# Layer 0's softmax maxima from block-diagonal queries in the context stage; attention by pairs of heads; layer 0's sums on VectorE

## What was changed

- Layer 0's maxima for all four blocks are found in the context stage. The queries of 4 heads are laid in a block-diagonal tile of 128 rows, 30 queries of each head, 120 columns; one matmul of 128 rows x 120 x 512 keys gives the scores of 4 heads, with keys along the free axis. K0's high part stays in SBUF for it. 144 such matmuls go in 72 pairs into one pair of banks; VectorE reduces each pair. Half of them stand in the V0/K0 groups, half in the K1/V1 groups. A turn and small transfers bring the maxima to the queries' row.
- Both attentions work by pairs of heads: two matmuls of scores fill a pair of banks and one exponential reads both. Probability buffers go from 4 to 6.
- Layer 0's sums are added by VectorE, not GpSimd, and fewer key tiles are summed by matmuls.
- Layer 1's maxima have queries on partitions and keys as columns too (90 x 512), reduced straight from the banks, with no fold or turn.
- Layer 0 has 8 key slots, not 10, 6 of them loaded early.

```diff
+        self.HALF = KB * 2 * NMT // 2
+        self.tops_at = {}
+        for b in range(1, self.NB):
+            for r in range(2 * NMT // 2):
+                self.tops_at.setdefault(at((self.V0, b, 0)) + min(r, 7), []).append((b - 1) * NMT + r)
+        self.SECOND_AT, self.TOPS_END = at((self.K1, 1, 3)), len(self.groups) - 4
+        begin = at((self.K1, 2, 2))
+        for r in range(self.HALF):
+            self.tops_at.setdefault(begin + r * (self.TOPS_END - begin) // self.HALF, []).append(self.HALF + r)
...
+            self.k_high = c.sb("k_high", [P, KC, NK], F32R)
+            self.q_laid = c.sb("q_laid", [P, 2, NMT, P // HD0 * MT], F32R)
...
-            self.first_banks = [c.bank(f"first{i}") for i in range(2)]
+            self.top_banks = c.bank("tops", 2)[:, :].rearrange("p (n t) -> p n t", n=2)
...
+            for i, k in enumerate(self.tops_at.get(j, [])):
+                if i == 1:
                     low_group(j - 1)
+                dve.wait_ge(self.tops_full, k + 1)
+                half, b, gl, i0 = next(self.top_products(k))
+                columns = self.part[:, half, b, gl * NMT + i0:gl * NMT + i0 + 2]
+                dve.tensor_reduce(columns, self.top_banks[0:P // HD0 * MT, :, :], AX.X, ALU.max).then_inc(self.tops_free, 1)
...
+        def top_pair(k):
+            wait(pe, self.tops_free, k)
...
+            for s, (half, b, gl, i) in enumerate(self.top_products(k)):
+                g = 2 * half + gl
...
+                ins = pe.matmul(self.top_banks[0:P // HD0 * MT, s, :], self.q_laid[:, gl, i, :],
+                                self.k_high[:, g, b * TB:(b + 1) * TB], start=True, stop=True)
+            ins.then_inc(self.tops_full, 1)
...
-               pe_units=((4, 8, 12), (1, 3, 5, 7, 9, 11, 13, 14, 15)),
-               lag=1, values_after=(2, 3), steps_from=(2, 0))
+               pe_units=((9, 13), (9, 13, 14, 15)), lag=2, values_after=(0, 0), steps_from=(2, 0),
+               buffers=6, slots=8, early=6, sums_by_vector=True)
...
-               pe_units=((), (1, 3, 5, 7, 9, 11, 13, 15)),
-               lag=2, values_after=(0, 1), steps_from=(2, 0))
+               pe_units=((9, 13), (9, 11, 13, 15)), lag=2, values_after=(0, 0), steps_from=(2, 0),
+               buffers=6, slots=6, early=3, sums_by_vector=False)
...
-                for h in range(NH):
-                    act.wait_ge(self.scores_ready, NH * U + h + 1)
...
-                    act.activation(self.probs[:, U % self.NBUF, h * TQ:(h + 1) * TQ], self.scores_bank(NH * U + h), ACT.Exp, scale=layer.scale).then_inc(self.probs_ready, 1)
+                for pair in range(NP):
+                    X = NP * U + pair
+                    act.wait_ge(self.scores_ready, X + 1)
...
+                    act.activation(out, ring[X % len(ring)][:, :, 0:TQ], ACT.Exp, scale=layer.scale).then_inc(self.probs_ready, 1)
...
+        if kind == "max":
+            dve.wait_ge(self.small_full, at + 1)
...
+            dve.tensor_reduce(part, banks[0:MQ, :, :], AX.X, ALU.max).then_inc(self.small_free, 1)
...
+                if self.layer.sums_by_vector and u in self.POOLED[n]:
+                    self.add_up(dve, n, u)
```

More of the change, by code:

```diff
@@ L33 @@
 BEFORE = NBEFORE * FRESH
+MT = 30
+NMT = TQ // MT
 TB = 512
@@ L315, in tiles_before, with top_products, high_of, lay_queries @@
         return sum(self.tiles(i)[0] for i in range(b))
[L317 to L321, removed]
+    def top_products(self, k):
+        half, r = divmod(k, self.HALF)
+        for s in (2 * r, 2 * r + 1):
+            yield half, s // (2 * NMT), s // NMT % 2, s % NMT
+    def high_of(self, j):
+        n, b, m = self.groups[j]
+        size = TQ if b == 0 else TB
+        if n == self.K0:
+            return self.k_high[:, m, (b - 1) * TB:b * TB]
+        return self.out_hi[:, self.nth(j) % self.COLS, 0:size]
+    def lay_queries(self, sp, half):
+        q = self.out[self.Q][0]
+        for gl in range(2):
+            for h in range(P // HD0):
+                rows = slice(h * HD0, (h + 1) * HD0)
+                sp.dma_start(self.q_laid[rows, gl, :, h * MT:(h + 1) * MT].bitcast(F32),
+                             q[rows, 2 * half + gl, :].rearrange("p (i j) -> p i j", j=MT)).then_inc(self.laid, 16)
     def cols_in_dram(self, eng, j):
@@ L653, in tensor @@
             step = 0
-            firsts = self.first_steps(j)
+            tops = self.tops_at.get(j, [])
             for kc in range(KC):
-                for x in firsts[kc:kc + 1]:
-                    self.first.product(pe, 0, x, self.first_banks)
+                if kc % 2 == 0:
+                    for k in tops[kc // 2:kc // 2 + 1]:
+                        top_pair(k)
                 if self.is_rows(j):
@@ L720, in __init__ @@
         self.HD = layer.hd
[L723 to L729, removed]
+        self.NP = NH // 2
+        self.steps = [("max", pair, t, c) for pair in range(self.NP) for t in range(NQT) for c in range(KB)] + [("shift", 0, 0, 0)]
         self.USES = len(self.steps)
@@ L742, in __init__ @@
         WIDTH = self.WIDTH = NH * TQ
+        self.NBUF = layer.buffers
         self.pe_units = [layer.pe_units[n == KC - 1] for n in range(KC)]
@@ L801, in __init__ @@
             self.end = c.top
[L802 to L804 removed]
+            self.pairs = [c.bank(f"pair{i}", 2)[:, :].rearrange("p (n t) -> p n t", n=2) for i in range(self.PAIRS)]
             self.outs, self.sum_ps = c.bank("outs"), c.bank("sum_ps")
@@ L818, in slot @@
         return (g * self.NH + h) % self.NSLOT
[L820 to L851, removed]
-    def pooled_upto(self, n, u):
-        n, u = (n, u) if u >= 0 else (n - 1, u + KT)
-        return self.added[n] + max(1, self.POOLED[n].index(u)) if n >= 0 and u in self.POOLED[n] else 0
     def first_here(self, before):
@@ L862, in straight, with block_steps, ring, step_banks @@
         return before is None and not self.first_elsewhere
+    def block_steps(self, n, u, before):
+        if n == KC - 1 or not self.first_here(before):
+            return []
+        return list(range(self.upto[n][u], self.upto[n][u + 1])) + ([self.USES - 1] if u == self.SHIFT_UNIT else [])
+    def ring(self, before):
+        return self.pairs[:-1] if self.first_here(before) else self.pairs
+    def step_banks(self, at):
+        return self.pairs[at % self.PAIRS] if at < self.USES else self.pairs[-1]
+    def pooled_upto(self, n, u):
+        n, u = (n, u) if u >= 0 else (n - 1, u + KT)
+        return self.added[n] + max(1, self.POOLED[n].index(u)) if n >= 0 and u in self.POOLED[n] else 0
     def load_keys(self, sp, heads):
@@ L957, in scalar @@
     def scalar(self, act, before=None):
-        NH, layer = self.NH, self.layer
+        NP, layer = self.NP, self.layer
         def keep_outs(n):
@@ L1040, in product @@
-    def product(self, pe, g, x, banks, before=None):
-        kind, h, kt = self.steps[x]
-        at = self.USES * g + x
-        bank = banks[at % len(banks)]
-        wait(pe, self.small_free, at - len(banks) + 1)
-        if kind == "max":
-            if kt == 0:
-                pe.wait_ge(self.k_loaded[self.slot(g, h)], 16 * self.NKP * ((g * self.NH + h) // self.NSLOT + 1))
-                if h == 0:
-                    pe.wait_ge(self.q_loaded[g], self.NQP * self.NH if g == 0 and self.straight(before) else 16 * self.NQP)
-            rows = self.layer.max_rows
-            ins = pe.matmul(bank[:, 0:TQ], self.k_st[self.slot(g, h)][0][0:rows, kt * P:(kt + 1) * P],
-                            self.q_st[g][0][0:rows, h, :], start=True, stop=True)
-        elif kind == "turn":
-            pe.wait_ge(self.small_free, self.USES * g + self.steps.index(("max", h, KT - 1)) + 1)
-            for t in range(NQT):
-                ins = pe.transpose(bank[0:MQ, t * P:(t + 1) * P], self.fold_sb[:, h, t * MQ:(t + 1) * MQ], self.K.ident[:, :])
-        else:
-            pe.wait_ge(self.small_free, at)
-            ins = pe.transpose(bank[0:self.NH * NQT, 0:MQ], self.top_sb[:, :], self.K.ident[0:MQ, 0:MQ])
@@ new lines, in gpsimd, with fold @@
+                if not self.layer.sums_by_vector and u in self.POOLED[n]:
+                    self.add_up(pool, n, u)
+    def fold(self, dve, g, x):
+        kind, pair, t, c = self.steps[x]
+        at = self.USES * g + x
+        banks = self.step_banks(at)
+        if kind == "max":
+            dve.wait_ge(self.small_full, at + 1)
+            if x == 0:
+                wait(dve, self.topped, g)
+            part = self.part_sb[:, :, c].rearrange("q (h t) -> q h t", t=NQT)[:, 2 * pair:2 * pair + 2, t]
+            dve.tensor_reduce(part, banks[0:MQ, :, :], AX.X, ALU.max).then_inc(self.small_free, 1)
+            return
+        dve.wait_ge(self.small_free, at)
+        dve.tensor_reduce(self.top_sb[:, :], self.part_sb[:, :, :], AX.X, ALU.max).then_inc(self.topped, 1)
+        dve.wait_ge(self.small_full, at + 1)
+        if g:
+            dve.wait_ge(self.shift_loaded[g - 1], 16)
```

(75 more changed lines are left out.)

209 lines of the change are left out of this document (110 added, 99 removed).

## The program it belongs to

```python
# layer 0: 16 heads of 32, layer 1: 8 heads of 64; q (1024 x 512), k and v (2048 x 512) per batch
attn = jnp.einsum('bhqd,bhkd->bhqk', q, k) * scale
attn = jax.nn.softmax(attn, axis=-1)
out = jnp.einsum('bhqk,bhkd->bhqd', attn, v)
# layer 0: x = q_x + out @ Wo.T + bo;  x = x + silu(x @ W1.T + b1) @ W2.T + b2
# layer 1: x = x + mha(norm(x), norm(ctx));  x = x + states(scan over tokens) @ Cmat + mod
```

## Baseline

| what | us |
|---|---|
| time, median of 3 | 658.87 (656.64 to 658.89) |
| span of the profiled execution, slowest core | 657.8 (cores: 646.6 to 657.8) |
| TensorE busy | 572.6 (87%) |
| VectorE busy | 332.2 (50%) |
| GpSimd busy | 284.3 (43%) |
| ScalarE busy | 258.6 (39%) |
| chain that ended last: TensorE, DMA, VectorE | 71%, 9%, 9% |

### Profiler output for the unedited kernel

How to read it: one execution, slowest core, us unless ns; L and a number is a source line. 1 busy time by engine, 2 the same in 40 slices (tenths; PEclk the granted TensorE clock), 3 DMA queues, 4 the chain that set the end, 5 groups by cost and what they waited for, 6 DMA issues and landing times.

```text
span 657.8 us, 10168 instructions; the slowest of 8 cores (646.6 to 657.8 us)
## 1 busy us (share of the span) xinstructions
PE 572.6 (87%) x3583; PEld 441.8 (67%) x3583; DVE 332.2 (50%) x731; ACT 258.6 (39%) x639; POOL 284.3 (43%) x201
## 2 busy tenths in 40 slices
PE   1799999997999969999999998899788999999653
PEld 1678778886888846667665568898645676667532
DVE  4762453313665007758688363474453565752402
ACT  3333423312211225556566746552103454453240
POOL 1563050120051015688787824562143877862210
PEclk9899999997999988999999998988857999999855
DMA  8548546596899353064340306789188593100001
GB/s 232 145 144 234 182 150 204 173 235 224 225 270 226 110 133 73 1 146 113 86 140 2 129 1 174 251 191 226 57 218 182 113 202 127 58 3 0 10 0 38
DMA packets 49397, 89.26 MB, mean 136 GB/s; under 512 B 4847, under 2 KB 25455, under 8 KB 45181
## 3 DMA queue, kind: packets, MB, share of 16 engines
q1 hardware_dynamic: 49341, 88.55, 49.2%
HBM read 60.58 MB, written 27.93 MB: 135 GB/s over the span
## 4 chain that ended last, share of the span: by engine, by line
PE 71%; DMA 9%; DVE 9%; ACT 3%; issue 3%; POOL 2%; SPq 1%; POOLq 1%; DVEq 0%; ACTq 0%
PE ctx_acc L666 22%; PE att_outs L1125 11%; PE att_scores L1171 10%; PE att_small L1053 9%; DMA ffn_raw<-w2T 2%; PE ffn_y L1436 2%; DMA ctx_x_in<-ctx 2%; PE recur_z L1892 2%; PE ffn_z L1423 2%; POOL ffn_w_lo L1321 2%; PE out_acc L1228 2%; PE att_small L1171 1%; DMA ctx_w_raw<-wq0T 1%; DMA k_lo<-ctx_out_lo 1%; PE ctx_turned L631 1%
## 5 line engine op out<-in xcount | busy, mean ns | idle before, releaser
L1016 POOL TENSOR_TENSOR att_sums<-att_sums,att_probs 128x540 f32<-128x540 f32 (+1 forms) x86 | 160.5, 1867 | 50.0 <-ACT att_probs L986 44.7
L986 ACT ACTIVATE att_probs<-att_scores 128x270 f32<-128x270 f32 x347 | 123.7, 400 | 99.0 <-PE att_scores L1171 95.7
L1031 DVE TENSOR_TENSOR att_fold<-att_fold,att_small 128x270 f32<-128x270 f32 x300 | 110.5, 429 | 45.2 <-PE att_small L1053 45.1
L1171 PE MATMUL att_scores<-att_q_stack,att_k_stack 97*128 97x270 f32 (+1 forms) x463 | 112.3, 308 | 4.7 <-DMA att_q_stack<-att_top_row 2.3
L1053 PE MATMUL att_small<-att_q_stack,att_k_stack 96*128 96x270 f32 (+1 forms) x320 | 102.9, 364 | 11.2 <-DMA att_q_stack<-q_lo 4.5
L1053 PEld LDWEIGHTS att_small<-att_q_stack,att_k_stack 96*128 96x128 f32 (+1 forms) x320 | 61.6, 199 | 46.3 <-DVE att_fold L1031 18.1
L1171 PEld LDWEIGHTS att_scores<-att_q_stack,att_k_stack 97*128 97x128 f32 (+1 forms) x463 | 78.7, 194 | 17.1 <-issue 7.9
L1125 PE MATMUL att_outs<-att_probs,att_v 128*32 128x270 f32 (+1 forms) x768 | 75.6, 407 | 0.0
L666 PE MATMUL ctx_acc<-ctx_x_hi,ctx_w_hi 128*128 128x512 f32 x128 | 51.5, 402 | 4.5 <-DVE ctx_out_lo L525 4.5
L666 PE MATMUL ctx_acc<-ctx_w_hi,ctx_x_hi 128*128 128x512 f32 x128 | 51.6, 403 | 2.6 <-DVE ctx_out_lo L525 2.6
L604 ACT ACTIVATE ctx_out_hi<-ctx_acc,kept_bias 128x512 fp32r<-128x512 f32 x32 | 21.8, 689 | 78.4 <-PE ctx_acc L666 62.4
(11 more groups left out here) (235 smaller groups left out, 1002.0 us busy)
## 6 DMA issues: line engine op xcount, KB each, us to landing
k_hi<-ctx_out_hi SPq DMA_DIRECT2D x32, 256.0 KB, 2.6
k_lo<-ctx_out_lo SPq DMA_DIRECT2D x32, 256.0 KB, 2.8
v<-ctx_out_rows SPq DMA_DIRECT2D x32, 256.0 KB, 3.4
att_k_stack<-k_hi SPq DMA_DIRECT2D x32, 256.0 KB, 6.3
att_v<-v SPq DMA_DIRECT2D x8, 1024.0 KB, 9.4
att_k_stack<-k_hi SPq DMA_DIRECT2D x16, 512.0 KB, 10.9
ctx_x_in<-ctx SPq DMA_DIRECT2D x4, 1024.0 KB, 7.2
att_k_stack<-k_lo SPq DMA_DIRECT2D x16, 256.0 KB, 5.8
```

The costliest lines, as they stand in the source:

```text
L986: act.activation(self.probs[:, U % self.NBUF, h * TQ:(h + 1) * TQ], self.scores_bank(NH * U + h), ACT.Exp, scale=layer.scale).then_inc(sel ...
L1016: pool.tensor_tensor(acc, old, self.probs[:, (KT * n + u) % self.NBUF, :], ALU.add).then_inc(self.pooled, 1)
L1031: dve.tensor_tensor(fold, fold, bank[:, 0:TQ], ALU.max).then_inc(self.small_free, 1)
L1171: ins = pe.matmul(self.scores_bank(X), k_st[s][0:rows, u * P:(u + 1) * P], q_st[s][0:rows, h, :], start=(s == 0), stop=(s == len(layer.sta ...
```

## Expected

The prediction took TensorE to set the time where the change acts. From 658.9 us: context +31, attention start -4, attention 0 -48, attention 1 0, feed-forward +1, sum 639; it predicted 638 us, 8 times in 10 between 620 and 654.

## On the chip

Change in run time: +5.4%.

The changed kernel takes 692.97 us (median; 692.17 to 694.67), against 657.91 us for the kernel before on the same chip: a ratio of 1.0537, 95% interval 1.0511 to 1.0562, slower by 35 us. The profiled execution's span was 690.5 us.

The account below looks back on a forecast made before the run.

Parts of the forecast that it names:

- 144 products, 33 us: Context: layer 0's maxima become 144 matmuls of 512 columns at 0.228 us each, adding 33 us of TensorE time.
- 8 us for TensorE's waits: Context: TensorE waits 8 us for VectorE's reductions, some 1.4 us for each of 72, to free the one pair of banks.
- Block 0's maxima leave, -10 us: Context: block 0's 64 products of 270 columns and their turns leave it, saving about 10 us.
- -4 us at the attention's start: Start of the attention: the load of queries that held it for up to 5.8 us is needed later, saving 4 us.
- Attention 0, "-48 us": Layer 0's attention: three blocks at 21.5 us and the last at 27 us, 91.5 against 140 us, saving 48 us.
- Attention 1, "0": Layer 1's attention: fewer but wider maxima, wider exponentials and nearly the same sums, so no change in time.
- The strongest way to the slower side: Context reductions queue behind VectorE's other work (+35 us more), and VectorE's sums hold the attention at 28 us a block: 676 us.

## Review

### Why the prediction was wrong

Forecast were 638 us (620 to 654), measured 693. The main cause: the maxima of layer 0, moved into the context stage, cost 69 us there together with a reordering of VectorE's work that came with them, not the 41 that the forecast gave them (33 for the products, 8 for the waits). The reordering: VectorE computes the low part of each group's result, after which the group's accumulator bank is free, one group later than before. With the maxima left out and the low part put back in its own turn, the rest of the change took 0.949 of the time before, 33.5 us less. From there the steps add up, in ratios of 657.9 us:

| step | ratio after it | us |
|---|---|---|
| everything but layer 0's maxima, low parts in their own turn | 0.9490 | -34 |
| low part of a group computed one group later | 0.9677 | +12 |
| 144 products, laid queries loaded, no reductions | 1.0222 | +36 |
| 72 reductions that TensorE waits for | 1.0537 | +21 |

The intervals of the first three ratios are 0.9443 to 0.9537, 0.9546 to 0.9808 and 1.0120 to 1.0325, and the first comes from another measurement than the next two, so the three costs are known to 7 to 11 us each. Single traces divide the context alike: on cores 4 to 7 its last group came, on average, at 224, 236, 276 and 290 us in the four kernels, steps of 12, 40 and 14 us.

The context is half of the miss. By stages, the context grew by 58 us where 31 were forecast; attention 0 with its start shrank by 40 where 52 were forecast; attention 1 grew by 12 where nothing was.

Point by point:

- **"144 products, 33 us": right.** In clean stretches a pair of them lengthens a group from 2.81 to 3.27 us, and 72 x 0.46 = 33 us. **The load of the laid queries had no term:** TensorE stood 7.1 us for them and then ran at a granted clock of 0.5, the 1.2 GHz level, for several us. The first V0 group, ahead of which that stop falls, came at 61.7 to 64.9 us on the eight cores, and at 52.0 to 55.3 with the maxima left out.
- **"8 us for TensorE's waits": the step that failed.** It was worked out from how long a reduction takes (1.4 us; measured 1.22) against the room in a group. What stands in front of a reduction in VectorE's order was left out, and most of it is a wait. VectorE takes its instructions in their order, and when it stood 7.55 us for the load of the next tokens, the reduction behind it freed the banks late and TensorE stood 6.7 us. The Trainium skill, "PSUM — Partial Sum Buffer", section "Engine vs sequencer instructions", calls VectorE's queue strictly first in, first out; the trace agrees, with the reduction at 88.25 us only after the statistics at 85.58. With a wait of 4.17 us for the same load the kernel before stopped TensorE for 1.05 us, because the low part that it needed next had been taken ahead of the wait. The reductions cost 21 us, the low part's delay 12. With the load issued one group earlier and the statistics behind the reductions 12 us came back. VectorE's work counts as well: at one place in the context a reduction stood behind a 2.73 us split of weights, TensorE stopped for 2.3 us, and this stop stayed when the load was moved.
- **The delay of the low part was overlooked.** The diff's core had the call for the group before; in the kernel before it stood there only for the groups with block 0's maxima, and the forecast took it for the same work at the same place. It puts the freeing of an accumulator bank behind VectorE's waits for tokens: without any maxima in the kernel TensorE stopped for 4.8 to 6.4 us at the first of them, and on the slowest core for 4.07 us at the second, with the clock at half after it.
- **The clock was left out.** The long stops cost more than their length: after 6.7 us without work, a matmul of 512 columns came every 0.43 us in place of 0.23 for nearly the whole next group. The granted clock from 24 to 160 us is 0.86, in 24 to 140 us of the kernel before it was 0.99. The Trainium skill, "TensorE: Matmul & The Clock Gate", part 1 on the clock gate, says that an idle TensorE is put to 1.2 GHz and a busy one to 2.4; the trace agrees: both levels are in it, and a stretch without matmuls stands before each fall in the context.
- **"Block 0's maxima leave, -10 us": right in its sum, in part by luck.** Without any maxima in the context and with the low parts in turn, the last group came 9.9 us earlier than in the kernel before. Where block 0's products had stood 11 us went; a pause of the kernel before ahead of the K1 groups went too, 4 us, which the forecast did not have; and ahead of it the context took 5 us more. Part of that is one more cost that nobody named: in every version of the changed kernel, on every core, a plain group of 12 matmuls takes 2.81 us, not 2.72, near 6 us over 64 groups. Its cause is open.
- **"-4 us at the attention's start": near.** Between the context's last matmul and the attention's steady work TensorE stood 6.1 us before and 3.0 after; a wait of 2.8 us for the row of maxima took the place of the one for queries.
- **Attention 0, "-48 us": right in direction, too large.** It shrank by 40 us with its start, or by 36 from 140 us to 104. The forecast gave each of three blocks 21.5 us by ScalarE's busy time; they take 25.0, 24.2 and 27.0 us, which is 12 us more. ScalarE is not busy throughout: in the trace it does four exponentials of 0.54 us each and then stands 0.56 us for scores, while TensorE does two tiles' values at once, 2.72 us for two key tiles. A dip of the clock to 0.5 at 368 us and the wait of the high part for the reciprocals add to single blocks (on the eight cores a full block without a dip took 24.2 us, one with a dip 26.8 to 27.0). No run was made on this; it is read from the trace alone. ScalarE in attention 0 after the change:

```profile
318.20 2.16 ACT L1026 ACTIVATE att_probs<-att_pair 128x540 f32<-128x540 f32 x4 [1.02 <-PE att_pair L1219]
320.92 2.16 ACT L1026 ACTIVATE att_probs<-att_pair 128x540 f32<-128x540 f32 x4 [0.56 <-PE att_pair L1219]
```

  The last block took 28 us, forecast were 27.
- **Attention 1, "0": failed, +12 us.** Columns and exponentials were weighed, and not that the pair of banks kept for the maxima is filled and reduced by turns. A round of two products, a reduction of 1.22 us and the hand-overs takes 2.0 to 2.2 us, 12 times in a block of 16 key tiles, and a key tile took 1.6 us before. With each bank of the pair waited for and reduced by itself, the three blocks took 84 us in place of 92 and the kernel was 13 us faster, give or take 8. About 6 us of the loss stay; of that the wider products were not measured apart.
- **The strongest way to the slower side** named the single pair of banks and reductions that queue behind VectorE's other work, and put 676 us on it. The place was right, the mechanism in the smaller part: most of the time is VectorE's wait for a load. Nor did VectorE's sums hold the attention at 28 us a block. Its own terms, 35 us in the context and 6.5 us in each of three blocks, add up to 693 us and not 676; that this is the measured time is luck, as the attention's part of it did not happen.

### What to carry to other kernels

When an engine that frees banks for TensorE also waits for DMA, everything behind that wait inherits it. List what stands behind each wait in that engine's order, and ask how long the consumer can run without it; the busy share (VectorE was at half) did not show it. Two banks that are filled and reduced together are one buffer, not two: free them one by one. And price a stop of TensorE with its half-clock stretch.

### What the runs showed of the hardware

- VectorE's maximum over 1,024 fp32 columns read from PSUM takes 1.22 us with 120 as with 90 partitions, and two of 512 take nearly the same together (2.53 us for four).
- VectorE adds 1,080 fp32 columns in 1.27 us. GpSimd took 2.53 us for the same shape in the kernel before, while VectorE worked beside it. VectorE's splits of the weights (the subtraction of 512 columns) took 1.84 us in attention 0 before, with GpSimd at its sums, and 0.69 us after, with GpSimd nearly idle; the cause was not tried by itself.
- An exponential of 540 columns in one instruction over two banks takes 0.62 us, against two of 0.40 us.
